# Edge attention: the last maxima found beside the sums of 16 parts, in one more round of the stretch loop

### What is the reference?

```python
# hidden 128, 8 heads of 16
q, k, v = heads(h @ Wq + bq), heads(h @ Wk + bk), heads(h @ Wv + bv)
e = heads(edge_attr_128 @ We)
k_e, v_e = k[src] + e, v[src] + e
alpha = einsum('ehd,ehd->eh', q[dst], k_e) / sqrt(16)
m = segment_max(alpha, dst)
a = exp(alpha - m[dst])
z = segment_sum(a, dst)
out = segment_sum((a / z[dst])[:, :, None] * v_e, dst)
```

### What does the change do?

The stretch loop gets one more round of 16 parts (`k == STRETCHES`), with no attributes to turn and no scores. In it the engines run the jobs of the last maxima and, between them, the weighing, products and additions of parts 176 to 191. The end starts at part 192 and has 16 parts. The products of the new round use the loop's single set of PSUM banks; `add_sums` makes four additions one after the other, without score work between them. Hunks that only let the engines' programs call the round (`range(STRETCHES + 1)`) are left out but for one.

```diff
@@ -1156,7 +1156,7 @@
                 norm_rows(norm, source, function, event)(act, g, target)
 
 
-        TAIL_PART = ALL_PARTS - SUM_LAG
+        TAIL_PART = FIRST_PART[STRETCHES - 1]
         RING2 = 2
 
         def part_weights(k, i, r):
@@ -1185,6 +1185,11 @@
                 with engine.Fori(first, turns) as i:
                     for r in range(PARTS):
                         step(i, r)
+
+        def drain(step, parts=STRETCH_PARTS[STRETCHES - 1]):
+
+            for p in range(parts):
+                step(p // PARTS, p % PARTS)
 
         def stretch_loop_of_two(engine, k, step):
 
@@ -1204,7 +1209,7 @@
             at = FIRST_PART[k] + r - back
             n = i * PARTS + at
             if isinstance(n, int):
-                of = stretch_of(max(n, 0))
+                of = stretch_of(min(max(n, 0), ALL_PARTS - 1))
             else:
                 of = k if back < UNROLLED * PARTS else k - 1
             return n, of, i + (at - FIRST_PART[of]) // PARTS, at % PARTS
@@ -1267,7 +1272,7 @@
                 if not isinstance(n, int) or PARTS <= n < ALL_PARTS:
                     att_load(sp, n, rn)
                 n, _, _, rn = part_of(k, i, r, STORE_BACK)
-                if not isinstance(n, int) or n >= 0:
+                if not isinstance(n, int) or 0 <= n < ALL_PARTS:
                     value_store(sp, n, rn)
                 m, of, turn, rm = part_of(k, i, r, LOAD_BACK)
                 if summed_in_loop(k, m):
@@ -1275,10 +1280,10 @@
                         sp.wait_ge(sem("h_moved"), 16)
                         sp.wait_ge(sem("x_added"), GROUPS)
                     value_load(sp, m, turn + FIRST_PART[of] // PARTS, rm)
-            stretch_loop(sp, k, step)
-            if k == STRETCHES - 1:
-                for p in range(STRETCH_PARTS[k], STRETCH_PARTS[k] + STORE_BACK):
-                    step(p // PARTS, p % PARTS)
+            if k < STRETCHES:
+                stretch_loop(sp, k, step)
+            else:
+                drain(step)
 
         TAIL_RING = 2 * PARTS
         TAIL_SUMS, TAIL_HOTS, TAIL_ADD_BACK = 3, 2, 2
@@ -1383,7 +1388,8 @@
                 nc.scalar.activation(hot_t[:, r % RING2], banks(1), ACT.Relu, bias=1.0, scale=-1.0).then_inc(sem("att_copied"), 1)
 
             def step(i, r):
-                copy(part_of(k, i, r, 0)[0], r)
+                if k < STRETCHES:
+                    copy(part_of(k, i, r, 0)[0], r)
                 if k and isinstance(i, int):
                     p = i * PARTS + r
                     for at, name, g in jobs(k - 1):
@@ -1400,7 +1406,7 @@
                 m, _, _, rm = part_of(k, i, r, HOT_BACK)
                 if summed_in_loop(k, m):
                     hot_act(act, m, rm)
-                if k and isinstance(i, int):
+                if 0 < k < STRETCHES and isinstance(i, int):
                     p = i * PARTS + r
                     first = (p - RESETS_FROM) * RESETS_AT_ONCE
                     if 0 <= first < RUNS:
@@ -1411,11 +1417,10 @@
                 act.wait_ge(sem("reset_out"), 16)
                 act.wait_ge(sem("table_out"), KV_TABLE)
                 load_resets(act, 0, 0, RUNS)
-            stretch_loop(act, k, step)
-            if k == STRETCHES - 1:
-                for _, name, g in jobs(k):
-                    job_act(act, k, name, g)
-                exp_act(act, k)
+            if k < STRETCHES:
+                stretch_loop(act, k, step)
+            else:
+                drain(step)
 
         def job_act(act, k, name, g):
 
@@ -1470,7 +1475,12 @@
 
                 pe.wait_ge(value_in[r], 32 * (whole + 1))
                 pe.sem_inc(sem("turn"), 1)
-                pe.wait_ge(sem("att_copied"), 2 * (m + HOT_BACK + 1))
+                if k < STRETCHES:
+                    pe.wait_ge(sem("att_copied"), 2 * (m + HOT_BACK + 1))
+                else:
+                    pe.wait_ge(sem("att_copied"), 2 * ALL_PARTS)
+                    pe.sem_inc(sem("turn"), 1)
+                    pe.wait_ge(sem("hot_by_act"), m)
                 pe.sem_inc(sem("turn"), 1)
                 for u in range(U):
                     last = nc.tensor.matmul(banks(1)[:, u * P:(u + 1) * P], edge_factors(1, r)[:, u * P:(u + 1) * P], node_factors(1),
@@ -1508,23 +1518,22 @@
                     turn(n, local + FIRST_PART[of] // PARTS, r, part_of(k, i, r, HOT_BACK + 1)[0],
                          jobs_until(k - 1, p) if p is not None else 0)
                 n, _, _, rn = part_of(k, i, r, 1)
-                if not isinstance(n, int) or n >= 0:
+                if not isinstance(n, int) or 0 <= n < ALL_PARTS:
                     products(n, rn)
                 if p is not None:
                     for at, name, g in jobs(k - 1):
                         if at == p:
-                            job_pe(pe, k - 1, name, g, FIRST_PART[k] + p + 1)
+                            job_pe(pe, k - 1, name, g, min(FIRST_PART[k] + p + 1, ALL_PARTS))
                 m, of, local, rm = part_of(k, i, r, HOT_BACK)
                 if summed_in_loop(k, m):
                     hot_again(m, local + FIRST_PART[of] // PARTS, rm)
                 m, _, _, rm = part_of(k, i, r, SUM_BACK)
                 if summed_in_loop(k, m):
                     sums(m, rm)
-            stretch_loop(pe, k, step)
-            if k == STRETCHES - 1:
-                step(STRETCH_PARTS[k] // PARTS, 0)
-                for _, name, g in jobs(k):
-                    job_pe(pe, k, name, g, ALL_PARTS)
+            if k < STRETCHES:
+                stretch_loop(pe, k, step)
+            else:
+                drain(step)
 
         def tail_pe(pe):
 
@@ -1601,9 +1610,16 @@
                 if sums:
                     add_sum(dve, m, 3, blocks[3], sum_place(6, 3))
 
+            def add_sums(m):
+                blocks = sums_arrived(m)
+                for u in range(U):
+                    add_sum(dve, m, u, blocks[u], sum_place(6, u))
+
             def step(i, r, pair=0, half=0):
                 n, of, turn, rn = part_of(k, i, r, 2)
-                if not isinstance(n, int) or n >= 0:
+                if isinstance(n, int) and n >= ALL_PARTS:
+                    add_sums(part_of(k, i, r, ADD_BACK)[0])
+                elif not isinstance(n, int) or n >= 0:
                     at = n if isinstance(n, int) else FIRST_PART[k] + half * PARTS + r - 2
                     score_part(n, of, turn, rn, part_of(k, i, r, ADD_BACK)[0], at % KV_RING, (0 if isinstance(n, int) else pair) + at // KV_RING)
                 m, of, turn, rm = part_of(k, i, r, WEIGH_BACK)
@@ -1616,12 +1632,11 @@
                             phase(dve, chain, k - 1)
                     if FIRST_PART[k] + p - ADD_BACK + 1 in FIRST_PART[1:k]:
                         rescale_dve(dve, chain, FIRST_PART.index(FIRST_PART[k] + p - ADD_BACK + 1))
-            stretch_loop_of_two(dve, k, step)
-            if k == STRETCHES - 1:
-                for p in range(STRETCH_PARTS[k], STRETCH_PARTS[k] + 2):
-                    step(p // PARTS, p % PARTS)
-                for _, phase in max_phases:
-                    phase(dve, chain, k)
+            if k < STRETCHES:
+                stretch_loop_of_two(dve, k, step)
+            else:
+                drain(step)
+                add_sums(TAIL_PART - 1)
 
         def tail_dve(dve, chain):
 
@@ -1882,7 +1897,7 @@
                                             bass.IndirectOffsetOnAxis(src_col[:, at:at + 1], 0)).then_inc(rows_in[n % KV_RING], 16)
 
         gate_factors_in = (attr_in, value_in)
-        gate_factors_before = ((U + 1) * TURNS + 2 * SUM_LAG // TAIL_RING, 2 * TAIL_PART // PARTS + 2 * SUM_LAG // TAIL_RING)
+        gate_factors_before = ((U + 1) * TURNS + 2 * (ALL_PARTS - TAIL_PART) // TAIL_RING, 2 * TAIL_PART // PARTS + 2 * (ALL_PARTS - TAIL_PART) // TAIL_RING)
 
         def gate_sp(sp):
             def load(i, r, pair, half):
@@ -2109,7 +2124,7 @@
             att_sp_begin(sp)
             sp.wait_ge(sem("g_used"), p_q.out0 + p_q.number(GROUPS, 0))
             sp.dma_start(node_rows(d_h), h).then_inc(sem("h_moved"), 16)
-            for k in range(STRETCHES):
+            for k in range(STRETCHES + 1):
                 att_sp(sp, k)
             tail_sp(sp)
             dense_sp(sp, 2)
...
```

### What does the profiler show before the change?

One profiled execution on the slowest core, in us unless ns is written; L12 is line 12 of the kernel. 1 busy time (PEld: TensorE's weight loads), 2 busy tenths in 40 slices (PEclk: granted clock), 3 DMA queues, 4 the chain that ended last, 5 costly groups with the idle time before them and its releaser, 6 DMA issues.

```text
span 5090.2 us, 89978 instructions
## 1 busy us (share of the span) xinstructions
PE 3994.4 (78%) x24308; PEld 2997.9 (59%) x24309; DVE 2823.1 (55%) x9255; ACT 1254.4 (25%) x3168; POOL 2503.0 (49%) x2529
## 2 busy tenths in 40 slices
PE   1000179888999878888887459999999999999996
PEld 1000146545666767777776436666666888777775
DVE  7889641113113678888888761123113566666666
ACT  0000210001001233333333340001001355444445
POOL 7777787760000677777776000000000477777774
PEclk6555589999999989999998679999999755555555
DMA  9983056445553788888888225554554433333333
GB/s 368 364 315 107 11 165 190 147 144 172 192 192 114 222 241 254 256 258 253 258 255 241 61 70 190 191 193 141 191 193 147 119 107 106 106 106 106 107 106 92
DMA packets 547607, 897.12 MB, mean 176 GB/s; under 512 B 99458, under 2 KB 401572, under 8 KB 541110
## 3 DMA queue, kind: packets, MB, share of 16 engines
q1 hardware_dynamic: 429558, 614.86, 37.6%
q0 software_dynamic: 106912, 224.30, 16.2%
q10 hardware_dynamic: 10912, 55.32, 3.0%
HBM read 734.69 MB, written 159.48 MB: 176 GB/s over the span
## 4 chain that ended last, share of the span: by engine, by line
PE 48%; POOL 24%; issue 13%; DMA 6%; DVE 5%; ACT 2%; ACTq 1%; DVEq 0%; POOLq 0%; SPq 0%
PE ps L822 24%; POOL d_adj L497 10%; POOL hw L1881 6%; POOL work L1881 6%; PE ps L1501 4%; DMA d_adj<-logits,address 4%; PE ps L1488 4%; PE ps L1490 3%; PE ps L1021 2%; PE ps L431 2%; PE ps L1940 2%; PE ps L1461 2%; POOL work L1349 1%; DMA hw<-d_keys 1%; PE ps L829 1%
## 5 line engine op out<-in xcount | busy, mean ns | idle before, releaser
L1881 POOL DMA_INDIRECT work<-tab_gate,src_col x416 | 398.5, 958 | 1341.0 <-DMA tab_gate<-logits 1214.5
L1349 POOL DMA_INDIRECT work<-tab_kv,src_col x624 | 625.4, 1002 | 740.9 <-PE ps L1021 551.0
L822 PE MATMUL ps<-hw 128*128 128x384 bf16 x5096 | 863.9, 330 | 67.3 <-DVE hw L801 35.6
L497 POOL DMA_INDIRECT d_adj<-logits,address x782 | 796.8, 1019 | 238.3 <-issue 227.1
L822 PE MATMUL ps<-hw,work 128*128 128x384 bf16 x5096 | 849.1, 327 | 15.6 <-DMA work<-d_adj 15.5
L875 DVE TENSOR_TENSOR work<-work,ps 128x128 f32 (+1 forms) x208 | 59.8, 288 | 1336.8 <-ACT work L854 1323.2
L822 PEld LDWEIGHTS ps<-hw 128*128 128x128 bf16 x5096 | 502.4, 99 | 401.3 <-DMA hw<-d_adj 44.7
L822 PEld LDWEIGHTS ps<-hw,work 128*128 128x128 bf16 x5096 | 499.5, 98 | 337.7 <-issue 16.0
L854 ACT ACTIVATE work<-ps 128x128 f32 x208 | 57.7, 277 | 1737.8 <-PE ps L822 1737.8
L1881 POOL DMA_INDIRECT hw<-tab_gate,src_col x416 | 398.6, 958 | 126.7 <-issue 126.7
L431 PE MATMUL ps<-work 128*128 128x132 f32 x1664 | 438.3, 445 | 6.5 <-DVE work L1978 4.7
(11 more groups left out here) (436 smaller groups left out, 6193.3 us busy)
## 6 DMA issues: line engine op xcount, KB each, us to landing
hw<-d_adj SPq DMA_DIRECT2D x104, 800.0 KB
work<-d_adj SPq DMA_DIRECT2D x104, 800.0 KB
d_adj<-acc SPq DMA_DIRECT2D x52, 1568.0 KB, 21.2
hw<-d_adj SPq DMA_DIRECT2D x104, 768.0 KB
work<-d_adj SPq DMA_DIRECT2D x104, 768.0 KB, 4.3
work<-attr_dram SPq DMA_DIRECT2D x832, 64.0 KB
hw<-d_keys ACTq DMA_DIRECT2D x49, 1024.0 KB, 8.7
hw<-d_value SPq DMA_DIRECT2D x192, 256.0 KB
```

What stands on the lines that cost most here:

```text
L497: pool.indirect_dma_start(d_adj, bass.IndirectOffsetOnAxis(address[:, tile:tile + 1], 0), counts[:, tile:tile + 1], None).then_inc(adj_out ...
L822: last = nc.tensor.matmul(at, adj_half[2 * s + hf][:, k, :], xs[:, b, :], start=b == 0, stop=b == BLOCKS - 1)
L1349: pool.indirect_dma_start(kv_rows[r][:, at % U, :], None, tab_kv, bass.IndirectOffsetOnAxis(src_col[:, at:at + 1], 0)).then_inc(rows_in[r] ...
L1881: pool.indirect_dma_start(gate_rows[n // PARTS % 2][:, n % PARTS * U + at % U, :], None, tab_gate, bass.IndirectOffsetOnAxis(src_col[:, at ...
```

### How long did it take before?

| what | value |
|---|---|
| time, median of 3 | 5084.9 us |
| profiled execution, its own time | 5092.04 us |
| its span in the trace | 5090.2 us |
| mean granted TensorE clock | 0.794 of full |
| PE busy | 3994.4 us (78%) |
| DVE busy | 2823.1 us (55%) |
| ACT busy | 1254.4 us (25%) |
| POOL busy | 2503.0 us (49%) |

### What was predicted before the run?

Where edge attention runs out, a one-at-a-time maxima chain, then parts set mostly by VectorE, were taken as the bound. Saving 57 us against 55 to 56 of cost, plus 5 for the low clock, gave 5088 us, range 5077 to 5101.

### Faster or slower?

New time over old: 1.0018, so close to no change.

| what | before | after |
|---|---|---|
| time, median | 5085.3 us | 5094.2 us |
| ratio of the times, 95% interval | | 1.0018 (1.0013 to 1.0024) |
| span of the profiled execution | 5090.2 us | 5103.1 us |
| last turn of attributes to the reciprocal behind attention | 105.2 us | 117.5 us |
| additions of one part, new round / end | - / 2.3 us | 4.0 us / 2.3 us |

What follows compares the result with a forecast made beforehand.

Steps and rivals of the forecast that it cites:

- within 0.2%: Whole kernel: time stays within 0.2% of before, chance 0.73; faster had 0.08 and slower 0.19.
- The mechanism: End of edge attention: sums of 16 parts run beside the maxima chain, saving 57 us; the added round costs 55 to 56.
- the clock: New round: TensorE about half idle, so some 5 of 15 parts run at the low clock, 1 us more each, 5 us.
- The saved side: End of attention: 37 us for 16 parts at 2.3 us, most of 20 us before the first addition; 57 us together.
- The three microseconds that a part takes at the high clock: New round: products 1.17 us, four additions about 1.5, handoffs 0.3; 3.0 us a part, 45 us for 15 parts.
- The two rounds with scores: Rounds that still compute scores: together they grow by 2.4 us.
- nothing behind attention wins the loss back: Behind the new round VectorE alone runs, so the 5 us lost to the low clock can't be won back.
- the max work: New round: the maxima need about 10 us of VectorE, of which 5 us don't fit beside the products.
- The restart of the end: Between the new round and the end: restarting the end costs 3 us.
- The strongest way to the slower side: New round all at the low clock, max jobs' waits holding up the sums: 4.2 us a part, about 5102 us; slower had 0.19.

### Why was the prediction nearly right, and what was too small in it?

The prediction gave 5088 us, within 0.2% of before, with 5077 to 5101 as range. Measured were 5094.2 against 5085.3 us, 0.18% slower (0.13 to 0.24), so "within 0.2%" was met barely. The mechanism was the predicted one; one term, the clock, was much too small.

**Main cause of the outcome.** The change moves the sums of 16 parts from the end, where a part takes 2.3 us, into a round of the loop, where it takes 4.0 us, to hide the chain of the last maxima beside them. The end has three sets of PSUM banks; the new round has one, so that TensorE's products (2.15 us) and VectorE's additions (1.61 us) of neighbouring parts can't overlap. From the last turn of attributes on the trace has 69.9 us added (2.5 until the last scores, 63.5 for the round, 3.9 until the end adds) and 57.6 us saved, 12.3 us in all. With the max jobs put behind the round instead of into it, the kernel took 5109.6 us beside 5097.3 for the changed kernel on the same chip: hiding the chain of maxima saved 12 us, and without it the round would have cost 22 us over before.

**Two factors in the 4.0 us, both shown by experiment.** With a second set of banks in the round and nothing else changed the kernel took 5085.5 us, 12 us less than the changed kernel. This holds more than the set alone: the granted clock in the round rose from 0.50 to 0.71 on average. With one set, but TensorE kept busy by unread products (and a 3.2 MB load moved behind the loads of the end), the clock was 1.00 in the round, a part without max work took 3.02 us, and the kernel took 5089.4 us beside 5087.4 for before. The low clock goes with the waits that the single set makes, since filling them lifted it, and since without any max work in the round it stayed at 0.50: TensorE waits in every part, its eight passes take 2.15 us rather than 1.17, and this lengthens the very chain that makes it wait.

The Trainium skill ("TensorE: Matmul & The Clock Gate", What's actually happening) says that the array runs at one of two rates, 1.2 or 2.4 GHz, according to how busy it has been; the traces agree, 2.15 and 1.17 us for the same eight passes. The same page (Loop structure matters more than you think) says that VectorE's copying out of PSUM doesn't cool the array when the next matmuls follow immediately. Here they had to wait for the additions, and the round ran at 0.50.

**What was right.** The saved side: 57 us predicted (20 for the chain, 37 for 16 parts), 57.6 measured. The three microseconds that a part takes at the high clock: 3.02 measured, in a round where the clock was held up. The two rounds with scores were to grow by 2.4 us and grew by 2.5, in part by luck: 0.87 us of it was a wait for gathered rows, and when the same kernel ran again it was 1.5. That nothing behind attention wins the loss back held nearly: the reciprocal is 13.8 us late in the trace, the end of the span 12.9.

**The term that was mis-sized.** "A part of it at the low clock, some 5 of 15 parts, 5 us": all parts of the round without scores ran at the low clock, both in this trace and when the kernel ran again, which is 0.99 us times 14 gaps, 14 us. Of the max work 5 us were said not to fit beside the products: 2.8 didn't fit; at the high clock, for which it had been priced, it was 7.8. The two are coupled, and the prediction added them as if they weren't: a slower part has longer waits, in which VectorE does max work for nothing. The net price of the clock was 58.9 - 50.1 = 8.9 us. The restart of the end was put at 3 us and took 3.9. The round took 63.5 us where 55 were summed (45 for the parts, 5 for the max work, 5 for the clock). That the time still fell well inside the range owes something to luck: the terms missed by 9.5 us in the trace, the medians by 6.

The strongest way to the slower side, the round at the low clock throughout with 4.2 us a part, was described as it came (58.9 us in 14 gaps are 4.2 each). Its time, 5102, doesn't follow from the terms: 15 parts of 4.2 us with 2.4 and 3 us, less the 57 saved, are 11 us more than before, 5096, and the max work is already in the 4.2. With 5096 this way would have lain 2 us beside the measured median; it was among the 19% given to slower.

**Open.** The medians show 8.9 us (7 to 12), the two traced executions 12.4 and 11.0 us between the last turn and the reciprocal. This isn't settled; executions of one kernel differ by up to 18 us, and those traced were slow ones of their kernels (5105.1 and 5103.8 us, and 5092.0 for before). The moving of the 3.2 MB load wasn't tried alone; in the changed kernel the end starts right behind the last addition (2850.98 to 2851.19 us), so nothing says that it would help there.

### What carries over to other kernels?

Work moved beside a chain of dependent steps to hide it is priced at what it costs in its new place, not in the old one: count the PSUM sets there, and if there is one, a part costs products plus additions plus two handoffs. Where one set makes TensorE wait in every part, try the sum with the low clock for the whole stretch, and not for a share of it: here three traces of such a round (the changed kernel twice, and once without max work in it) had it low throughout, though the end, which alternates too, goes between both levels. And costs that fill each other's waits must not be added one by one: here taking 1 us a part away brought 8.9 us in place of 13.9, since the max work then showed.

### What did the runs show of the hardware?

The clock fell after TensorE had waited 3.87 us ahead of the round's second part, and it stayed low for the 61 us of the round, though no later wait was longer than 2.9 us and TensorE was busy for 41.8 us of 61 (it was slow, and so looked busier):

```profile
2788.00:2849.00 61.00, 41.81 (x188) 34.19 (x188) 34.11 (x101) 11.84 (x32) 0.00 (x0) 0.50 0.41 116
```

```profile
2779.00:2829.00 50.00, 43.41 (x351) 37.81 (x351) 34.21 (x101) 11.95 (x32) 0.00 (x0) 1.00 0.28 79
```

The first window is the changed kernel's round, the second that of the kernel with TensorE fed in all long waits: waits of at most 1 us, and the high clock throughout. In the changed kernel it came back only in the end, where TensorE goes from part to part without waits:

```profile
2855.17 2.18 PE L1561 MATMUL ps<-hw 128*128 128x136 f32 x8
...
2860.46 1.82 PE L1561 MATMUL ps<-hw 128*128 128x136 f32 x8
...
2862.53 1.19 PE L1561 MATMUL ps<-work 128*128 128x136 f32 x8
```

The length of one wait doesn't decide it in these traces. With less feeding the clock fell behind a wait of 2.05 us; in the end of the kernel before it fell behind waits of 0.8 and 1.1 us (2.15 us for the eight passes at 2856.59 and 2839.54); and in the kernel with the most feeding it stayed high over one of 2.41 us, just ahead of the second window. The page of the Trainium skill named above (A second HAM failure mode: psum-queue depth-cycling) tells of short idle stretches that make the clock go up and down; the unfed round didn't go up and down, it stayed down.

One large load ahead of others on SyncE's queue delayed them: the issue of the first value load (256 KB) behind the 3.2 MB load took 6.4 to 9.1 us in the six kernels that have it there, the kernel before among them (8.28), in place of 0.4. Of the changed kernel run again, the delayed issue and the next one of the same kind:

```profile
2829.88 8.04 SPq L1331 DMA_DIRECT2D hw<-d_value  x1
...
2838.42 0.41 SPq L1331 DMA_DIRECT2D hw<-d_value  x1
```

In the changed kernel that was hidden; in both kernels with a shorter round the end waited 5.2 us for a load. With the 3.2 MB load behind the others it didn't wait.
